# A two-layer vision tower: nine tiles of 128 tokens, eleven attention units, four row tiles

## What was changed

Nearly every line is written anew; the arithmetic is that of before.

- All work by token runs on nine tiles of 128 tokens, which cut across images. The second attention of a tile takes as keys the tile and the 32 tokens before it, under a mask of its own for each tile; its product with V has two weights (this tile's and the last one's probabilities).
- The linear attention has eleven units, ten of 3 images and one of 2. K and Q are computed for groups of units of 108, 216 (four times) and 180 tokens.
- The scores use four row tiles of 32 partitions, which hold a pair of heads each. Q is spread to two copies (the even and the odd heads), by ScalarE alone, in place of eight. The four tiles write four banks.
- The denominators of a group are packed: a quarter of its tokens on each of four blocks of 32 partitions. One reciprocal of at most 54 columns follows, and four row-tiled products spread the result to the features.
- A bank belongs to no part of the work. Each piece on TensorE names its bank in one list for the whole kernel, and waits only until the last holder of that bank has been read. All engines have such a list, with no step structure.
- The first weight and the first tile of tokens are loaded and split in three pieces. The position rows are repeated five times in DRAM and loaded from there into the tile that becomes h, which is updated in place.
- The low-rank product adds onto the bank of the base product, and logits, their negated maximum and the gate take fewer instructions.

```diff
-STEP_IMGS = 8
-STEPS = B // STEP_IMGS
-STOK = STEP_IMGS * NTOK
-IMGS = [3, 3, 2]
+STEPS, STOK = B * NTOK // P, P
+NT = STEPS
+UT = [3 * NTOK] * 10 + [2 * NTOK]
+UO = [3 * NTOK * u for u in range(11)]
+GROUPS = [[0], [1, 2], [3, 4], [5, 6], [7, 8], [9, 10]]
+GMAX = max(GW)
...
+PE_ORDER = """
+spread:@0 tok:0@1 tok:1@2 tr0:0@3 tr0:1@4 k:0.0@5 k:0.1@6 v:0@7 v:1@0 q:0.0@1 tok:2@2 q:0.1@3 tok:3@4 S:0@5760 gm:@1
...
-        qexp = sb("qexp", [P, KT, HPT, STOK])
-        S = sb("S", [P, U, NH, TMAX])
+        h = sb("h", [P, NT, E])
+        kx = sb("kx", [P, KT, 1 + NT * P])
+        qs = sb("qs", [P, 2, KT, 2, GMAX])
+        rden = sb("rden", [P, GMAX // 4])
+        rdenb = sb("rdenb", [P, 2, KT, GMAX])
+        S = sb("S", [P, 2, 4, 4, TMAX])
...
+            def take(name, signal, value, k=0):
+                b = BANK[name][k]
+                if b in handed:
+                    pe.wait_ge(*handed[b])
+                handed[b] = (signal, value)
+                return bank[b]
...
+            def wide_step(name, w):
+                def step(g, f):
+                    j, t = KT * g + f + 1, slice(GO[g], GO[g] + GW[g])
+                    o = take(f"{name}:{g}.{f}", s[f"{name}T_ready"], j)
+                    pe.wait_ge(s["xn0_lo_ready"], last_tile(GO[g] + GW[g]) + 1)
+                    pe.wait_ge(s["w_lo_ready"], SPLIT.index(w) + 1)
+                    product3(o[:, 0:GW[g]],
+                             [((w_hi[w][:, k, f * P:(f + 1) * P], w_lo[w][:, k, f * P:(f + 1) * P]),
+                               (xn0_hi[:, k, t], xn0_lo[:, k, t])) for k in range(KT)]).then_inc(s[f"{name}_mm"], 1)
+                return step
...
+            def scores_step(u):
+                t, g = UT[u], GROUP_OF[u]
+                lo = UO[u] - GO[g]
+                o = [take(f"S:{u}", s["s_masked"], 4 * u + j + 1, j) for j in range(4)]
+                pe.wait_ge(s["kT_ready"], KT * g + KT)
+                pe.wait_ge(s["qs_ready"], KT * g + KT)
+                for f in range(KT):
+                    for j in range(4):
+                        ins = nc.tensor.matmul(
+                            o[j][0:t, f * 2 * t:(f + 1) * 2 * t].rearrange("p (e t) -> p e t", e=2),
+                            kx[32 * j:32 * j + 32, f, 1 + UO[u]:1 + UO[u] + t],
+                            qs[32 * j:32 * j + 32, g % 2, f, :, lo:lo + t],
+                            start=True, stop=True, tile_position=(32 * j, 0))
+                        if f == KT - 1:
+                            ins.then_inc(s["s_mm"], 1)
...
+            def den_step(g):
+                w = GW[g] // 4
+                o = take(f"den:{g}", s["den_floor"], g + 1)
+                pe.wait_ge(s["pick_ready"], KT)
+                pe.wait_ge(s["qk_ready"], KT * g + KT)
+                for f in range(KT):
+                    for q in range(4):
+                        ins = nc.tensor.matmul(o[32 * q:32 * q + 32, 0:w], pick[:, f, 0, :],
+                                               qk[:, g % 2, f, q * w:(q + 1) * w],
+                                               start=(f == 0), stop=(f == KT - 1), tile_position=(0, 32 * q))
+                ins.then_inc(s["den_mm"], 1)
...
+            def denb_step(g):
+                w = GW[g] // 4
+                o = [take(f"bc:{g}", s["rdenb_ready"], 4 * g + q + 1, q) for q in range(4)]
+                pe.wait_ge(s["spread_ready"], 1)
+                pe.wait_ge(s["rden_ready"], g + 1)
+                for f in range(KT):
+                    for q in range(4):
+                        ins = nc.tensor.matmul(o[q][:, f * w:(f + 1) * w], spread[32 * q:32 * q + 32, f, :],
+                                               rden[32 * q:32 * q + 32, 0:w], start=True, stop=True,
+                                               tile_position=(32 * q, 0))
+                        if f == KT - 1:
+                            ins.then_inc(s["rdenb_mm"], 1)
...
+            def pv_step(i):
+                o = take(f"pv:{i}", s["h3_ready"], i + 1)
+                pe.wait_ge(s["probT_ready"], i + 1)
+                pe.wait_ge(s["v1_ready"], i + 1)
+                product(o[:, 0:E], [(probT[:, i % 2, j, :], v1[:, (i - 1 + j) % 3, :])
+                                    for j in range(1 if i == 0 else 0, 2)]).then_inc(s["pv_mm"], 1)
...
+            def q_spread_step(g, f):
+                w = GW[g]
+                act.wait_ge(s["qT_ready"], KT * g + f + 1)
+                act.wait_ge(s["parity_ready"], 1)
+                if g >= 2:
+                    act.wait_ge(s["s_mm"], 4 * (GROUPS[g - 2][-1] + 1))
+                for e in range(2):
+                    ins = nc.scalar.activation(qs[:, g % 2, f, e, 0:w], qT[:, g % 2, f, 0:w], ACT.Copy,
+                                               scale=parity[:, e:e + 1])
+                ins.then_inc(s["qs_ready"], 1)
...
+            def floor_step(g):
+                w = GW[g] // 4
+                dve.wait_ge(s["den_mm"], g + 1)
+                if g:
+                    dve.wait_ge(s["rdenb_mm"], 4 * g)
+                nc.vector.tensor_scalar(rden[:, 0:w], bank[BANK[f"den:{g}"][0]][:, 0:w], DEN_EPS, None,
+                                        ALU.max).then_inc(s["den_floor"], 1)
+                dve.wait_ge(s["den_floor"], g + 1)
+                nc.vector.reciprocal(rden[:, 0:w], rden[:, 0:w]).then_inc(s["rden_ready"], 1)
...
```

More of the change, by code:

```diff
@@ new lines, with last_tile, last_unit @@
+GO = [UO[g[0]] for g in GROUPS]
+GW = [sum(UT[u] for u in g) for g in GROUPS]
+GMAX = max(GW)
+GROUP_OF = [k for k, g in enumerate(GROUPS) for _ in g]
+TAIL = 32
+PIECES = 3
+NX = 3
+CP = KC // PIECES
+def last_tile(t):
+    return (t - 1) // P
+def last_unit(i):
+    return min(((i + 1) * P - 1) // TMAX, NU - 1)
+PE_ORDER = """
+spread:@0 tok:0@1 tok:1@2 tr0:0@3 tr0:1@4 k:0.0@5 k:0.1@6 v:0@7 v:1@0 q:0.0@1 tok:2@2 q:0.1@3 tok:3@4 S:0@5760 gm:@1
+tr0:2@2 av:0@3 k:1.0@4 k:1.1@5 tr0:3@7 v:2@0 q:1.0@6 q:1.1@1 den:0@2 v:3@4 bc:0@5726 S:1@1042 S:2@5673 den:1@0 av:1@1
@@ new lines, with run @@
+maskadd:8 rs0:4 xl:5 rs1:0 rs1:1 hb:4 hc:0 hc:1 rs0:5 xl:6 hb:5 xl:7 qk:2.0 qk:2.1 xl:8 rs2:0 rs2:1 qk:3.0 qk:3.1
+rs0:6 hb:6 rs1:2 rs1:3 rs0:7 hc:2 hc:3 hb:7 rs1:4 rs0:8 hc:4 hb:8 rs3:0 rs2:2 xd:0 qk:4.0 rs2:3 qk:4.1 rs2:4 qk:5.0
+o:0 qk:5.1 rs1:5 hc:5 rs1:6 rs3:1 hc:6 rs3:2 xd:1 rs1:7 hc:7 xd:2 rs2:5 rs1:8 hc:8 rs3:3 o:1 rs3:4 o:2 rs2:6 xd:3 xd:4
+rs2:7 rs2:8 rs3:5 xd:5 rs3:6 rs3:7 xd:6 rs3:8 xd:7 o:3 o:4 xd:8 o:5 o:6 o:7
+"""
+def run(steps, order):
+    for word in order.split():
+        step, _, at = word.partition("@")[0].partition(":")
+        steps[step](*[int(x) for x in at.split(".") if x])
@@ L94, in vit_tower_kernel, with __init__, wait_ge @@
+class Once:
+    def __init__(self, engine):
+        self.engine, self.passed = engine, {}
+    def wait_ge(self, signal, value):
+        if self.passed.get(signal.name, 0) < value:
+            self.passed[signal.name] = value
+            self.engine.wait_ge(signal, value)
 def vit_tower_kernel(nc, a):
@@ L134, in vit_tower_kernel @@
[L134 to L137, removed]
+        rows = sb("rows", [P, 4 * E + NE])
+        bproj, bv, bo, baseb = [rows[:, k * E:(k + 1) * E] for k in range(4)]
+        routb = rows[:, 4 * E:4 * E + NE]
+        vecs = sb("vecs", [P, 4 * KT])
+        bq, bk, mur, muk = [vecs[:, KT * k:KT * (k + 1)] for k in range(4)]
+        bq1, bk1, nbq, nbk = [sb(n, [P, KT]) for n in ("bq1", "bk1", "nbq", "nbk")]
@@ L192, in vit_tower_kernel @@
[L192 to L199, removed]
+        attnT = sb("attnT", [P, KT, NT * P])
+        at = attnT
+        xn1T = sb("xn1T", [P, 2, KT, P])
+        xn2T = sb("xn2T", [P, KT, NT * P])
+        nlogit = sb("nlogit", [P, 2, NE])
+        nlmax, lsum, lrec = [sb(n, [P, NT]) for n in ("nlmax", "lsum", "lrec")]
+        lexp = sb("lexp", [P, 2, NE])
@@ new lines, in vit_tower_kernel @@
+        gate = sb("gate", [P, 2, NE], BF16)
+        z = sb("z", [P, 2, P])
+        zT = sb("zT", [P, 2, P])
+        v1 = sb("v1", [P, 3, E])
+        sm = sb("sm", [P, 2, TAIL + P])
+        prob = sb("prob", [P, 2, 2 * P])
+        probT = sb("probT", [P, 2, 2, P])
+        nmax, psm, prec = [sb(n, [P, NT]) for n in ("nmax", "psm", "prec")]
+        xd, xr, xk = [sb(n, [P, 2, KT, P]) for n in ("xd", "xr", "xk")]
+        kact = sb("kact", [P, 2, KT, P])
+        rt = sb("rt", [P, 2, E])
+        o_sb = sb("o_sb", [P, 2, E])
@@ new lines, in vit_tower_kernel, with split_count @@
+            "xr_ready", "xk_ready", "rk_mm", "krelu_ready", "rt_ready", "kact_ready", "kv_mm", "rkv_ready",
+            "out_ready", "last_ready",
+        ]}
+        w_loaded = {n: sem(n + "_loaded") for n in SPLIT + WHOLE}
+        wp_loaded = [sem(f"wp_loaded{p}") for p in range(PIECES)]
+        x0_loaded = [sem(f"x0_loaded{p}") for p in range(PIECES)]
+        x_loaded = [sem(f"x_loaded{k}") for k in range(NX)]
+        out_stored = [sem(f"out_stored{k}") for k in range(2)]
+        def split_count(i):
+            return PIECES + i
```

(131 more changed lines are left out.)

1274 lines of the change are left out of this document (564 added, 710 removed).

## What the kernel has to compute

```python
h = patches @ W_proj.T + b_proj + pos_emb                  # (32, 36, 256)
# linear attention, 16 heads of 16, on n = layernorm(h)
q, k = elu(n @ Wq.T + bq) + 1, elu(n @ Wk.T + bk) + 1;  v = n @ Wv.T + bv
num = einsum('bhtd,bhtde->bhte', q, cumsum(k x v));  den = max(einsum(q, cumsum(k)), 1e-6)
h = h + (num / den) @ Wo.T + bo
# eight gated low-rank experts, on n = layernorm(h)
gate = softmax(n @ router.T + router_b).astype(bfloat16)
h = h + n @ base_w.T + base_b + 2 * einsum(n @ lora_A, lora_B, gate)
# causal softmax attention over the 36 tokens of an image, one head, on n = layernorm(h)
h = h + softmax(mask((n @ Qw) @ (n @ Kw).T / 16)) @ (n @ Vw)
# channel mix, on n = layernorm(h), with p the token before
h = h + sigmoid(mix_r(n, p) @ W_r.T) * (relu(mix_k(n, p) @ W_k.T)**2 @ W_v.T)
```

## The kernel as it stood

| what | busy us | share of the span |
|---|---|---|
| TensorE (PE), products | 210.1 | 84% |
| TensorE (PEld), weight loads, which overlap them | 161.8 | 65% |
| VectorE (DVE) | 165.4 | 66% |
| ScalarE (ACT) | 116.7 | 47% |
| GpSimd (POOL) | 120.9 | 48% |

### One profiled run, no edit

The page is one execution under the profiler, slowest core; times in us unless marked ns, Lnnn a source line. Parts: engine busy times, 40 slices in busy tenths (PEclk is TensorE's granted clock), DMA queues, the critical chain, the costliest instruction groups (busy, mean ns, idle before and its releaser), DMA issues.

```text
span 249.7 us, 4555 instructions
## 1 busy us (share of the span) xinstructions
PE 210.1 (84%) x1536; PEld 161.8 (65%) x1536; DVE 165.4 (66%) x529; ACT 116.7 (47%) x356; POOL 120.9 (48%) x209
## 2 busy tenths in 40 slices
PE   0572997979999999999999999988999986679394
PEld 0561984657887767778877777766865853356283
DVE  5536287786594997974958879749479972633612
ACT  4513743213876534338766343377744403244421
POOL 5121489206647955186479461843955164030603
PEclk9997699999999999999999999999999997999779
DMA  6979321000000000033000000100000010000001
GB/s 192 243 199 313 83 53 38 0 3 4 0 0 0 4 0 3 18 84 90 3 0 3 0 3 17 33 1 0 1 3 1 0 46 5 0 0 3 0 0 47
DMA packets 16431, 9.31 MB, mean 37 GB/s; under 512 B 11069, under 2 KB 16409, under 8 KB 16409
## 3 DMA queue, kind: packets, MB, share of 16 engines
q1 hardware_dynamic: 16408, 9.03, 13.7%
HBM read 7.85 MB, written 1.18 MB: 36 GB/s over the span
## 4 chain that ended last, share of the span: by engine, by line
PE 45%; DVE 15%; issue 11%; POOL 10%; ACT 8%; SPq 6%; DMA 3%; POOLq 0%; DVEq 0%
PE bank L568 9%; PE bank L492 7%; PE bank L602 7%; PE bank L635 4%; POOL ln_rs L395 4%; PE bank L639 4%; DVE rden L952 3%; DMA xT<-in_x_dram 3%; SPq L288 2%; POOL ln_nb L398 2%; PE bank L520 2%; PE bank L659 2%; DVE ln_st L865 2%; PE bank L578 2%; PE bank L592 1%
## 5 line engine op out<-in xcount | busy, mean ns | idle before, releaser
L395 POOL TENSOR_TENSOR ln_rs<-ln_ve,mhalf 108x1 f32<-108x1 f32 (+1 forms) x48 | 28.2, 588 | 73.7 <-DVE ln_ve L882 73.7
L718 ACT ACTIVATE xn_back<-hB,ln_nb,ln_rs 108x256 f32<-108x256 f32 (+1 forms) x36 | 21.6, 599 | 46.7 <-POOL ln_nb L398 46.4
L568 PE MATMUL bank<-qexp,kT 128*108 128x432 f32 (+1 forms) x96 | 35.6, 491 | 2.0 <-ACT qexp L755 1.8
L492 PE MATMUL bank<-wp_hi,x_hi 128*108 128x256 f32 (+1 forms) x72 | 21.8, 302 | 10.0 <-DVE x_lo L841 8.6
L938 DVE TENSOR_TENSOR S<-bank,mask 108x432 f32<-108x432 f32 (+1 forms) x48 | 25.0, 548 | 1.7 <-PE bank L568 0.8
L441 POOL TENSOR_TENSOR qexp<-qT,headmask 128x864 f32<-128x864 f32 (+1 forms) x16 | 22.5, 1416 | 1.5 <-DVE qT L905 1.5
L568 PEld LDWEIGHTS bank<-qexp,kT 128*108 128x108 f32 (+1 forms) x96 | 14.1, 162 | 12.7 <-issue 4.9
L458 POOL TENSOR_TENSOR o_sb<-rkv,hB 108x256 f32<-108x256 f32 (+1 forms) x12 | 8.7, 728 | 25.9 <-DVE rkv L1063 25.6
L492 PE MATMUL bank<-wp_lo,x_hi 128*108 128x256 f32 (+1 forms) x72 | 20.7, 288 | 0.0
L520 PEld LDWEIGHTS bank<-ident,xn_back 108*128 108x128 f32 (+1 forms) x72 | 9.7, 147 | 17.0 <-ACT xn_back L718 12.7
L492 PE MATMUL bank<-wp_hi,x_lo 128*108 128x256 f32 (+1 forms) x72 | 20.7, 287 | 0.0
(11 more groups left out here) (142 smaller groups left out, 556.9 us busy)
## 6 DMA issues: line engine op xcount, KB each, us to landing
xT<-in_x_dram SPq DMA_DIRECT2D x8, 324.0 KB, 5.2
xT<-in_x_dram SPq DMA_DIRECT2D x4, 216.0 KB, 5.6
out_dram<-o_sb SPq DMA_DIRECT2D x8, 108.0 KB
S<-in_L_tok_W_proj_dram SPq DMA_DIRECT2D x2, 384.0 KB, 3.9
out_dram<-o_sb SPq DMA_DIRECT2D x4, 72.0 KB
wcat<-in_L_ffn_cat_dram SPq DMA_DIRECT2D x1, 272.0 KB, 6.5
S<-in_L_attn_Wk_dram SPq DMA_DIRECT2D x1, 256.0 KB, 4.0
S<-in_L_attn_Wv_dram SPq DMA_DIRECT2D x1, 256.0 KB, 4.4
```

The source lines that it names most:

```text
L395: nc.gpsimd.tensor_tensor(L.rs[0:t, u:u + 1], L.ve[0:t, u:u + 1], mhalf[0:t, :], ALU.pow).then_inc(L.rstd_done, 1)
L492: ins = nc.tensor.matmul(out_ap, lhs, rhs, start=(n == 0), stop=(n == len(terms) - 1))
L568: nc.tensor.matmul(bank[S_BANK[j % 2]][0:T[u], 0:4 * T[u]].rearrange("p (h t) -> p h t", h=4), kT[:, ft, OFF[u]:OFF[u] + T[u]], qexp[:, ft ...
L718: nc.scalar.activation(L.xn[0:t, u, :], h[0:t, u, :], ACT.Identity, bias=L.nb[0:t, u:u + 1], scale=L.rs[0:t, u:u + 1]).then_inc(L.xn_done, 1)
```

## A guess before measuring

The prediction took TensorE to bound the kernel, busy for 210.1 of 249.7 us. Savings and additions left its work near 152 us; with 44 us idle that made 196 us, range 183 to 215.

## Measured

New time over old: 0.7455, so faster.

The changed kernel takes 187.9 us (median of 4 runs, 187.6 to 190.1) beside 252.2 us for the kernel before on the same chip: a ratio of 0.7455, with a 95% interval of 0.7398 to 0.7511. The profiled execution spans 185.8 us.

The account below looks back on a forecast made before the run.

Parts of the forecast that it names:

- TensorE bounds the kernel, so its work is the sum: Whole kernel: TensorE, busy 210.1 of 249.7 us, sets the time, so the forecast adds up TensorE's own work.
- The projection's three terms take 63 us and lose 16: Patch projection: its three terms take 63.2 us and lose about 16 as twelve token units become nine full tiles.
- Five products with a weight streaming lose 16 us: Wo, concatenated weight, W_v, W_r and Vw: 64 us together, losing 16 by being issued a quarter less often.
- Row tiles take 26 us off the scores: Linear attention's scores: four row tiles overlap, so 35.6 us becomes about 9.5, taking off 26.
- K and Q may not get shorter with their columns: K and Q on 216 columns or fewer: passes that don't get shorter cost 16 us; chance one in three.
- Denominators and spreading take off 2: Linear attention's denominators: packing them and their spreading takes about 2 us off TensorE.
- The smaller terms: Lora product and V lose 3 us more; two products for attention times V and wider scores add about 5.
- A less crowded TensorE waits for chains, so 44 us idle: TensorE's middle: waits for layer norm, gate and softmax chains; idle time 44 us, against 40 before.
- 190 us of work at 70% busy makes 265 us: Slower case: K, Q and row tiles both fail, and single-buffered banks in fixed order leave TensorE sparse; slower 0.04.

## Looking back

### Why the prediction was right, and where its steps were wrong

The forecast was 196 us, with a range of 183 to 215, and the kernel took 187.9 us where 252.2 were before. Direction and size were right. The sum was 152 us of work for TensorE plus 44 us of idle time; the trace has 167.5 plus 18.3. Two errors of opposite sign, +15.5 and −25.7 us, partly cancelled. That the sum came within 10 us of the span is in part luck.

**The main cause.** TensorE has 42.6 us less work (210.1 to 167.5), in a kernel in which its work sets the time, and its idle time fell by 21.3 us (39.6 to 18.3). In the new kernel, scores put back to full height add 20.7 us of work and 18 us of time; token products run twelve times in place of nine add 23.3 us of work and 24 of time; with both the kernel takes 232 us (a single run), so they add up. So of the 64 us, 18 are row tiles and 24 the quarter fewer executions. The remaining 21 or 22 are what the new kernel gains with both taken back: with 213.8 us of work, against 210.1 in the kernel before, it is idle for 16.6 us and not 39.6.

The idle time hangs on the list of banks. The new kernel with only its bank numbers changed takes 217 us with a plain rule over all eight banks, and 233 us with banks in two areas (0 to 4 for the work up to Wo, 5 to 7 for the rest), with the same instructions in the same order. The order of the pieces was never varied, nor were the single tiles and the loading in pieces, so what each of them has in those 21 us isn't shown.

In the old kernel the same kind of saving was worth nothing. Scores in two row tiles took 9.7 us less (ratio 1.001), and so it stayed with 12 us of VectorE's work gone too (1.000). Two of its four steps, those in its middle, took 100.0 us with the row tiles and 100.7 without, both at full clock.

**"TensorE bounds the kernel, so its work is the sum."** True after, wrong before. 19 to 20 us busy in 20 looked like a full engine, but in the chain between 60 and 160 us TensorE's work was about 46 us of 100 before, and is 98 after. One reason that busy time hides this: a recorded pass lasts 0.27 us while the next can start 0.11 us after it, so gaps of a tenth of a microsecond between pieces don't show.

**"The projection's three terms take 63 us and lose 16."** They take 29.4 us and lose 5. I had added rows whose passes overlap. This is the largest mis-sized term of TensorE's work, 11 us.

**"Five products with a weight streaming lose 16 us."** They lost 17.1 (Wo 3.5, wcat 3.3, Vw 3.3, W_r 4.6, W_v 2.4).

**"Row tiles take 26 us off the scores."** They took 23.7 off. Four tiles at once do 176 passes in 11.9 us, and one at a time in 32.9, which is 2.8 times as long. The Trainium skill, "TensorE: Matmul & The Clock Gate", section "Measured speedup vs the span model", gives 3.07 times for four row tiles of 32 with 512 columns; with 216 columns in a full kernel these runs come near it.

**"K and Q may not get shorter with their columns."** The sum left this out, and it was given a chance of one in three. The doubt was sound and its price too high: K rose by 2.3 us and Q by 1.5, not 16 together, again since I used the 0.33 us that a pass lasts and not the 0.11 to 0.13 between starts.

**Not in the sum:** G, W_k and the transposes, which stream tokens, lost 10 us. I had held their columns to be their cost. The passes of G start 0.11 us apart with 72, 108 or 128 columns alike, so nine tiles in place of twelve units save a quarter of that time.

**"Denominators and spreading take off 2."** They add 1.7 us of TensorE's work (4.5 to 2.3 + 4.0); what they save is VectorE's, where the reciprocals fell from 15.0 to 2.7 us. VectorE ended at 120.9, where 121 was forecast, and does not bound the kernel.

**The smaller terms.** The low-rank product and V lost 1.3 us where 3 were forecast (6.7 to 5.5 and 11.0 to 10.9); attention times V and the second attention's scores cost 2.8 where 5 were (6.7 to 9.1 and 6.1 to 6.5).

**"A less crowded TensorE waits for chains, so 44 us idle."** This step failed, and with 25.7 us it is the largest error of the forecast. Between 60 and 160 us TensorE is idle for 0.2 us, and after 160 us for 3.5, where the last 50 us had 15.2 before. How I read it: single tiles in flight, each with a bank that is free when its turn comes, cover each other's layer norms and softmax, and products held back for the end cover the last tile's chain. The runs bear out the part of the banks, with 38.7 and 45.8 us of idle time under the other two bank lists; the rest is argued from the traces.

**"190 us of work at 70% busy makes 265 us."** The quotient is 271; the case did not arise.

**The clock.** It adds to what a gap costs. With banks in areas TensorE has 27.5 us more of idle time, and the same passes take 15.8 us longer, at a mean clock of 0.911 against 0.963. Of the two levels, 1.2 and 2.4 GHz, that is 41 against 14 us at the lower (0.089 x 229.1 x 2, 0.037 x 185.8 x 2); if TensorE was busy throughout that difference of 27 us, half of it, 13.5 us, is what the clock added to the passes (an estimate), out of those 15.8. The Trainium skill, "TensorE: Matmul & The Clock Gate", section "A second HAM failure mode: psum-queue depth-cycling", describes a kernel whose cycling through banks leaves short gaps and makes the clock drop and return; this case's runs agree, with 0.963, 0.934 and 0.911 as the bank list gets worse.

**What stays open.** The lists of pieces and of banks were laid out for each other. The runs show what other bank lists cost under this order, not what the best areas could do under an order of their own. Nor was row tiling measured in the new kernel under the other bank lists. What sets the pace of a step in the old kernel was not tried either: the chains name VectorE's running sum and reciprocals, the layer norms' steps on GpSimd and TensorE's own pieces by turns, and no run took more than one of VectorE's parts away.

### What to carry to other kernels

A saving on the busiest engine is worth time only where that engine's work is the chain. So look at its share of the chain in the stretch that you mean to shorten, not at its busy time: with 46 us of 100 in the chain two row tiles gained nothing, with 98 of 100 four of them gained 18 us. Lay out PSUM banks together with the order of the pieces, and measure with the bank list alone exchanged: here that was worth 27 to 44 us. Count a matmul pass by the distance between starts, not by its recorded length, and don't add groups whose passes alternate.

### What the hardware showed that I had not expected

In these traces a pass with a new 128-column weight starts about 0.11 us after the one before, even with far fewer columns to stream. In the kernel before, eight passes of G take as long with 72 columns as with 108:

```profile
79.00 1.09 PE L635 MATMUL bank<-xnT_back,G 128*128 128x108 f32 x8
81.16 1.03 PE L635 MATMUL bank<-xnT_back,G 128*128 128x72 f32 x8
```

Between starts the median is 0.112 us for G in both forms, and 0.112 us for K and Q with 216 and 180 columns; with 256 columns in the projection it is 0.117, with 288 in K and Q 0.13.

VectorE's scan (the running sum of K) over 288 columns takes 0.74 us in three of its eight executions in the kernel before. In the five that run beside GpSimd's spreading of Q it takes 1.0 to 3.4 us, in three of them 2.8 or more (lines of VectorE, then of GpSimd):

```profile
73.61 0.74 DVE L927 TENSOR_TENSOR_SCAN kcum<-restart,kT 128x288 f32<-128x288 f32 x1
...
132.00 2.80 DVE L927 TENSOR_TENSOR_SCAN kcum<-restart,kT 128x288 f32<-128x288 f32 x1
```

```profile
131.44 2.74 POOL L441 TENSOR_TENSOR qexp<-qT,headmask 128x864 f32<-128x864 f32 x2
```

The change has no such work on GpSimd, and its twelve scans of at most 216 columns take 0.38 to 0.67 us. Together that is 6.9 us less on VectorE. The Trainium skill, "SBUF — State Buffer", section "Who interferes with whom", says that a VectorE instruction with two SBUF inputs contends with a GpSimd instruction that reads SBUF, and these rows agree. It need not be the scan that pays: in the kernel after, one that had started 0.08 us before a GpSimd instruction with two SBUF inputs took its usual 0.59 us, and the product 2.15 us where six like it took 1.81 to 1.84. No run here took GpSimd's work away alone, so the link is read from the traces.
